# Even spacing of the row-max searches in an exact-softmax attention kernel, and the shift row sent through DRAM

### What does this kernel compute?

```python
th, ph, g = (conv1x1(x, w) for w in (w_theta, w_phi, w_g))       # (8, 64, 4096), from 512 channels
lat = softmax(th^T ph) @ g                                        # 4096 x 4096 scores for each image
sa_out = gamma_sa * conv1x1(lat, w_o) + x
enc = conv1x1(sa_out, w_theta)
lat2 = softmax(enc^T concepts^T) @ concepts                       # 256 concepts
out = gamma_moca * conv1x1(lat2, w_o) + sa_out
```

### What does the change do?

In a steady block each key tile has one search matmul: tiles 0 to 21 hold searches 10 to 31 of the next block, tiles 22 to 31 searches 0 to 9 of the block after that. The first block of a batch has all 32 of the next block in tiles 0 to 21 (some tiles two), then the ten; the last but one has 22. The shift row is made by VectorE, which negates the maxima, and two transfers: to a DRAM scratch, and back as a row of 512 elements of 4 bytes to partition 64. Only the first block of each batch keeps the four matmuls and ScalarE's copy.

```diff
+EARLY = 10
+def search_plan(first, late):
+    plan = [[] for _ in range(KEYTILES)]
+    due = KEYTILES - EARLY
+    for t in range(due):
+        lo, hi = (t * SEARCHES // due, (t + 1) * SEARCHES // due) if first else (t + EARLY, t + EARLY + 1)
+        plan[t] = [(1, i) for i in range(lo, hi)]
+    if not late:
+        for t in range(due, KEYTILES):
+            plan[t] = [(2, t - due)]
+    return plan
...
# SyncE
+            def load_shift_row(b, j):
+                done = counted(b * (BLOCKS - 1) + j)
+                sp.wait_ge(top_ready, done)
+                sp.dma_start(shift_store[j % 2, :, :], raw(neg_max[:, :])).then_inc(shift_stored, 16)
+                sp.wait_ge(shift_stored, counted(16 * done))
+                row = raw(queries_shift[64:65, j % 2, :]).rearrange("a (s p) -> a s p", s=SUBS)
+                sp.dma_start(row, shift_load[j % 2:j % 2 + 1, :, :], allow_slow_non_contiguous=True)\
+                  .then_inc(row_loaded[j % 2], 16)
...
                 if j < BLOCKS - 2:
                     load_next(b, j)
+                if j < BLOCKS - 1:
+                    load_shift_row(b, j + 1)
                 if side >= 1:
                     store_clat(b - 1, j)
...
# ScalarE
-                    if t == SHIFT_STEP + LEAD - 1 and not last:
-                        copy_shift(b, j + 1, 1 - parity)
...
# VectorE
+            def negate_max(b, j):
+                done = b * (BLOCKS - 1) + j
+                dve.wait_ge(row_max_ready, b * BLOCKS + j + 1)
+                if not (isinstance(done, int) and done == 1):
+                    dve.wait_ge(shift_stored, 16 * (done - 1))
+                nc.vector.tensor_scalar(neg_max[:, :], raw(row_max[:, :]), -1.0, None, ALU.mult).then_inc(top_ready, 1)
...
+                        for ahead, i in plan[t]:
+                            if ahead == 2 and i == 0:
+                                dve.wait_ge(row_max_ready, n + 2)
+                            take_max((n + ahead) * SEARCHES + i, tile_max[:, i % SUBS, i // SUBS:i // SUBS + 1],
                                      max_bank[i % 2])
+                            if i == SEARCHES - 1:
+                                finish_max(n + 1)
+                    if not last and t == KEYTILES - EARLY:
+                        negate_max(b, j + 1)
...
# TensorE
+                def planned(ahead, i):
+                    searched = 1 - parity if ahead == 1 else parity
+                    if i == 0:
+                        pe.wait_ge(search_q_loaded[searched], 16 * (b * (BLOCKS // 2) + (j + ahead) // 2 + 1))
+                    search(kb + ahead, searched, i)
...
-                        if t == SHIFT_STEP:
-                            shift_row(kb + 1)
+                    if not last and plan[t]:
+                        planned(*plan[t][0])
                     ahead = t + LEAD
...
-                            pe.wait_ge(shift_taken, kb + 2)
+                            pe.wait_ge(row_loaded[1 - parity],
+                                       16 * (b * (BLOCKS // 2 - parity) + (j + 2 - parity) // 2))
```

More of the change, by code:

```diff
@@ L29 @@
 SEARCHES = BLOCKS * SUBS
-SHIFT_STEP = 27
-SEARCHED = [min(SEARCHES, -(-(t + 1) * SEARCHES // 26)) for t in range(KEYTILES)]
+EARLY = 10
[9 more added lines that the diff above has]
+    return plan
 SETUP_STEPS = 6
@@ L65, in attention_kernel @@
     clat_dram = nc.dram_tensor("clat_scratch", (BATCH, PIXELS * LATENT), fp32).ap()
+    shift_dram = nc.dram_tensor("shift_scratch", (2, BLOCK), fp32).ap()
+    shift_store = shift_dram.rearrange("a (p s) -> a p s", s=SUBS)
+    shift_load = shift_dram.rearrange("a (p s) -> a s p", s=SUBS)
     lat_store = lat_dram.rearrange("b (j s p c) -> b j p s c", j=BLOCKS, s=SUBS, p=PART)
@@ L111, in attention_kernel @@
         row_max = sb("row_max", [PART, SUBS], fp32r)
+        neg_max = sb("neg_max", [PART, SUBS], fp32r)
         probs = sb("probs", [PART, NE, BLOCK])
@@ L167, in attention_kernel @@
         shift_loaded = [sem(f"shift_loaded{i}") for i in range(2)]
+        top_ready, shift_stored = sem("top_ready"), sem("shift_stored")
+        row_loaded = [sem(f"row_loaded{i}") for i in range(2)]
         sums_copied, sums_turned = sem("sums_copied"), sem("sums_turned")
@@ L233, in batch @@
                 attend(b, 0, 0, side, first=True)
-                with loop(0, (BLOCKS - 2) // 2) as pair:
+                with loop(0, (BLOCKS - 4) // 2) as pair:
                     attend(b, 2 * pair + 1, 1, side)
                     attend(b, 2 * pair + 2, 0, side)
+                with loop((BLOCKS - 4) // 2, (BLOCKS - 2) // 2) as pair:
+                    attend(b, 2 * pair + 1, 1, side)
+                    attend(b, 2 * pair + 2, 0, side, late=True)
                 attend(b, BLOCKS - 1, 1, side, last=True)
@@ L483, in mix_low_step, with attend @@
                                         raw(lane.mix_split[64:128, :]), ALU.subtract).then_inc(mix_low, 1)
-            def attend(b, j, parity, side, first=False, last=False):
+            def attend(b, j, parity, side, first=False, last=False, late=False):
                 n = b * BLOCKS + j
@@ L559, in copy_shift @@
             def copy_shift(b, j, parity):
-                act.wait_ge(shift_ready, b * BLOCKS + j + 1)
+                act.wait_ge(shift_ready, b + 1)
                 nc.scalar.activation(queries_shift[64:65, parity, :], max_bank[0][0:1, :], ACT.Copy)\
@@ L807, in attend @@
                     finish_max(n)
-                done = 0
+                plan = search_plan(first, late)
                 for t in range(KEYTILES):
                     if not last:
-                        for i in range(done, SEARCHED[t]):
-                            take_max((n + 1) * SEARCHES + i, tile_max[:, i % SUBS, i // SUBS:i // SUBS + 1],
+                        for ahead, i in plan[t]:
+                            if ahead == 2 and i == 0:
+                                dve.wait_ge(row_max_ready, n + 2)
+                            take_max((n + ahead) * SEARCHES + i, tile_max[:, i % SUBS, i // SUBS:i // SUBS + 1],
                                      max_bank[i % 2])
-                        if done < SEARCHES == SEARCHED[t]:
-                            finish_max(n + 1)
-                        done = SEARCHED[t]
+                            if i == SEARCHES - 1:
+                                finish_max(n + 1)
+                    if not last and t == KEYTILES - EARLY:
+                        negate_max(b, j + 1)
                     add_share(b, j, t - ADD_LAG)
@@ L1022, in attend @@
                     pe.wait_ge(shift_loaded[0], 16 * (b * (BLOCKS // 2) + 1))
-                    pe.wait_ge(shift_taken, kb + 1)
+                    pe.wait_ge(shift_taken, b + 1)
                     pe.wait_ge(values_ready, (b + 1) * BLOCKS + FIRST)
@@ L1050, in attend @@
                     if not last:
-                        for i in range(done + 1, SEARCHED[t]):
-                            search(kb + 1, 1 - parity, i)
-                        done = SEARCHED[t]
+                        for ahead, i in plan[t][1:]:
+                            planned(ahead, i)
                     if t % AV == AV - 1:
```

### Where does the old version spend its time?

One profiled execution on the slowest core, in us unless ns is written; L12 is line 12 of the kernel. 1 busy time (PEld: TensorE's weight loads), 2 busy tenths in 40 slices (PEclk: granted clock), 3 DMA queues, 4 the chain that ended last, 5 costly groups with the idle time before them and its releaser, 6 DMA issues.

```text
span 3720.8 us, 60161 instructions
## 1 busy us (share of the span) xinstructions
PE 3496.1 (94%) x15304; PEld 2079.9 (56%) x15304; DVE 2235.9 (60%) x3567; ACT 1815.4 (49%) x3073; POOL 2285.8 (61%) x1732
## 2 busy tenths in 40 slices
PE   6999999999999989999899999999999999999974
PEld 5555565556555565555655556555565556555542
DVE  6666366654666556664666646666466665666543
ACT  4444454445545555454554445454455545544531
POOL 2666556664666737777466665776556665666732
PEclk9999999999999999999999999999999999999986
DMA  4000120002222242222422223222232224122278
GB/s 136 11 13 8 45 69 21 20 16 91 83 71 74 69 134 64 70 70 69 128 77 76 76 73 104 77 76 73 93 106 75 76 63 121 50 77 71 66 233 266
DMA packets 215667, 296.93 MB, mean 80 GB/s; under 512 B 79537, under 2 KB 80049, under 8 KB 215473
## 3 DMA queue, kind: packets, MB, share of 16 engines
q1 hardware_dynamic: 215472, 294.70, 26.6%
HBM read 185.60 MB, written 83.89 MB: 72 GB/s over the span
## 4 chain that ended last, share of the span: by engine, by line
PE 79%; DVE 9%; issue 6%; ACT 2%; DMA 2%; POOL 1%; DVEq 0%; ACTq 0%; SPq 0%; POOLq 0%
PE sum_bank L1061 25%; PE max_bank L874 12%; PE score_bank L939 11%; PE score_bank L941 10%; DVE tile_max L712 6%; PE score_bank L904 4%; PE side_bank L904 3%; PE side_bank L992 3%; ACT probs L576 1%; PE side_bank L1007 1%; PE side_bank L952 1%; PE side_bank L892 1%; PE side_bank L954 1%; PE side_bank L1009 1%; DVE cqueries L778 1%
## 5 line engine op out<-in xcount | busy, mean ns | idle before, releaser
L463 POOL TENSOR_TENSOR pool_total<-pool_total,probs 128x512 f32<-128x512 f32 x1408 | 1808.1, 1284 | 737.9 <-ACT probs L576 660.6
L712 DVE TENSOR_REDUCE tile_max<-max_bank 128x1 f32<-128x512 f32 (+1 forms) x1920 | 1295.7, 689 | 869.9 <-PE max_bank L874 837.2
L576 ACT ACTIVATE probs<-score_bank 128x512 f32<-128x512 f32 x2048 | 1203.6, 599 | 1074.1 <-PE score_bank L941 1038.9
L1061 PE MATMUL sum_bank<-probs,values 128*64 128x512 f32 x4096 | 935.4, 598 | 0.0
L939 PE MATMUL score_bank<-queries,keys_high 128*128 (+1 forms) x2048 | 859.8, 420 | 43.7 <-ACT probs L576 30.8
L874 PE MATMUL max_bank<-keys_high,search_q 128*128 128x512 f32 x1792 | 815.7, 456 | 17.2 <-DVE tile_max L712 1.6
L941 PE MATMUL score_bank<-queries_shift,keys_low 128*128 128x512 f32 x2048 | 815.6, 398 | 0.0
L1061 PEld LDWEIGHTS sum_bank<-probs,values 128*64 128x64 f32 x4096 | 271.2, 136 | 531.4 <-issue 473.0
L874 PEld LDWEIGHTS max_bank<-keys_high,search_q 128*128 128x128 f32 x1792 | 338.9, 189 | 359.2 <-DVE tile_max L712 160.0
L939 PEld LDWEIGHTS score_bank<-queries,keys_high 128*128 128x128 f32 x2048 | 390.6, 191 | 225.2 <-ACT probs L576 114.1
L941 PEld LDWEIGHTS score_bank<-queries_shift,keys_low 128*128 128x128 f32 x2048 | 390.3, 191 | 71.7 <-issue 3.3
(11 more groups left out here) (158 smaller groups left out, 3206.6 us busy)
## 6 DMA issues: line engine op xcount, KB each, us to landing
x_in<-in_x SPq DMA_DIRECT2D x64, 1024.0 KB, 5.7
resid<-in_x SPq DMA_DIRECT2D x56, 1024.0 KB, 5.5
out<-resid SPq DMA_DIRECT2D x56, 1024.0 KB, 4.4
search_q<-queries SPq DMA_DIRECT2D x64, 256.0 KB, 3.0
lat_in<-lat_scratch SPq DMA_DIRECT2D x120, 128.0 KB, 3.1
mix_in<-lat_scratch SPq DMA_DIRECT2D x112, 128.0 KB, 3.2
mix_in<-clat_scratch SPq DMA_DIRECT2D x112, 128.0 KB, 3.3
queries_shift<-queries SPq DMA_DIRECT2D x64, 128.0 KB, 4.4
```

The costliest lines, as they stand in the source:

```text
L463: nc.gpsimd.tensor_tensor(pool_total[:, :], pool_total[:, :], probs[:, t % NE, :], ALU.add)\
L576: nc.scalar.activation(probs[:, t % NE, :], score_bank[t % 2][:, :], ACT.Exp).then_inc(probs_ready, 1)
L712: nc.vector.reduce_max(out, searched[:, :], AX.X).then_inc(max_taken, 1)
L1061: mm(sum_bank[half, :], values[:, u, :], probs[:, u % NE, :], start=u < 2, stop=u >= KEYTILES - 2).then_inc(probs_used, 1)
```

### How long did it take before?

| | before |
|---|---|
| median of three runs | 3722.34 us |
| profiled execution, its span | 3722.62 us, 3720.8 us |
| PE busy | 3496.1 us (94%) |
| VectorE, ScalarE, GpSimd busy | 60%, 49%, 61% |
| search matmuls (L874) | 1792 in loops, 815.7 us busy |
| search reductions (L712) | 1920, 689 ns each |
| shift row (L882) | 256 matmuls |

### What did the forecast say?

The prediction took TensorE to bound the kernel where the change acts. From 3722 us it added 36 for longer blocks of the third batch and later and took off 19 for gains elsewhere: 3739 us, range 3665 to 3800.

### What happened to the run time?

Run time went up by 2.6%.

| | before | after |
|---|---|---|
| median | 3723.28 us (4 runs) | 3817.73 us (4 runs, 3814.59 to 3823.22) |
| ratio, 95% interval | | 1.0255 (1.0238 to 1.0273) |
| span of the profiled execution | 3720.8 us | 3812.8 us |
| mean granted clock of TensorE | 0.975 | 0.965 |

A forecast was written before the change was run, and what follows sets the result against it.

The forecast's parts named there:

- the term of 1.0 us a block: Steady blocks of the third batch and later: each 1.0 us longer, six batches of six blocks, 36 us.
- a lateness of 1.5 us: At tile 22: the search-query load lands at 1614.4 us, the search begins at 1612.89, so 1.5 us too early.
- six blocks a batch: Third batch and later: six blocks in each of six batches take 1.0 us longer, 36 us.
- The gain of even spacing: Weight loads idle behind the search bank's reduction, 2.6 us a block: spreading the searches gives back some 1.2 us.
- the 14 blocks of the first two batches: Blocks without a mix: they gain about 1 us each; with six late blocks, 18 to 20 us back.
- The row through DRAM: The shift row's two transfers start after tile 22's reduction and should land before tile 29.
- The strongest way to the other side: Search-query load lands in time, all 56 blocks gain 1.2 us, about 3655 us; chance of faster by over 0.2%: 0.32.

### Why was the prediction wrong in its size?

**The direction held, and so did the wait; its cost per block was put too small.** The forecast was 3739 us, and the kernel took 3817.73. The change made TensorE need the search queries of two blocks ahead at tile 22, and SyncE issued their load behind four mix loads, which wait for GpSimd. That wait, with the lower clock that followed it in more than half of the cases, is the main cause of the measured 94 us: the 30 blocks that have it grew by 90.5 us, and what the other blocks lost (59.2 us in the first blocks of the batches) and gained (55.2 us) nearly cancels. With the one load moved ahead of the mix loads, and the rest of the change kept, the kernel took 3711.15 us instead of 3817.73; with the wait alone added to three blocks of each batch of the kernel before, it took 3750.71 us beside 3724.85.

**The step that failed: the term of 1.0 us a block, 36 us in all.** In the profile the blocks with the wait are 3.0 us longer on the mean (90.5 us over 30 blocks). Two things are in that. First the wait itself: where the clock stayed full, a block took 49.79 us, against 47.70 with the load moved, so it costs 2.1 us a block, 63 us over 30. The prediction had read a lateness of 1.5 us from the trace, said that time won ahead of tile 22 would lengthen it, and yet put the block at 1.0. Second, and left out altogether: the clock. In 17 of the 30 blocks the granted clock fell to its lower level, 1.2 GHz, after the wait; around one of them it was 0.52 of full over a stretch of 3.4 us. Those blocks took 51.63 us, 1.84 more than the 13 others, 31 us over 17; some 0.24 of the 1.84 is a longer wait, the rest goes with the clock. The two together are 94 us, and moving the load took 94 us off these blocks. The Trainium skill, in "TensorE: Matmul & The Clock Gate", section "HAM oscillation — how this bites in real kernels", describes this pattern: TensorE waits for a transfer, its clock is halved, and the next piece of work starts at half rate. The trace agrees in 17 of 30 blocks: behind the four longest waits (2.6 to 3.0 us without a matmul) the clock fell each time, behind the other 26 (1.7 to 2.3 us) 13 times.

**The number of blocks.** The prediction counted six blocks a batch. Block 0 shows no such wait: it has 32 searches in 22 tiles, so that its tile 22 comes later. In batch 3 the load was issued at 1416.01 us, and tile 22's search began at 1420.35, later than the 3.0 us that such a load takes to land. So it was five a batch, 30 in all.

**The gain of even spacing: 1.2 us a block forecast, 0.1 us measured in the blocks with the output step.** With the load moved these blocks take 47.70 us against 47.82 before. Over three blocks the waits for the search bank fell from 7.9 us to 3.1, but those for ScalarE's exponentials rose from 2.1 to 4.8, and 3.0 us of waiting for VectorE's residual sums came in, as six more reductions share the last ten tiles with them. The freed time turned into other waits. In the 14 blocks of the first two batches behind their first, without the output step, the gain was larger than forecast: 34.7 us, not 14, of which 9.7 came in two blocks that have ten searches fewer. Block 6 of batches 2 to 7 gained 20.5 us in all, but in part because it too has ten searches fewer.

**What was not counted: the first block of a batch.** It carries ten searches more, and with its projection it grew by 59.2 us over the eight batches. Moving the load left 55.6 us of that. At 0.23 us between one matmul and the next, ten searches are 2.3 us of TensorE, 18 us over eight batches. The idle time of the weight loads in these eight stretches rose by another 27 us, from 253 to 280. In it, the waits for a search bank behind VectorE's reduction grew from 26.7 to 52.4 us, while those for ScalarE's exponentials fell from 24.0 to 10.2: ten tiles hold two searches now, where six did before. Another 13.0 us is new: at the start of batches 3 to 6, where the batch loop starts over, the weight loads of the row-total turn (L996) waited for nothing that the profile names, 2.6 to 4.0 us each; the kernel before has no such wait there. The Trainium skill, "Runtime: NRT & Kernel Launch", section "Instruction fetch mechanics", says that a taken branch to code outside the present window stops an engine until the code is fetched. The changed kernel has one more pair of block bodies in its batch loop, so this would fit, but no run here took that pair away by itself: the cause stays open. What is left of the 59.2 us, some 14 us, no row accounts for; the granted clock of these stretches was a little lower (0.94 to 0.97 before, 0.93 to 0.96 after), which may be part of it.

**The row through DRAM.** Forecast to land in time, and it did: no wait of TensorE for it is listed in any profile, and the store that the load waits for landed 1.4 us after its issue.

**The strongest way to the other side**, the load in time and 1.2 us gained in 56 blocks for 3655 us, did not come true. With the load moved ahead of the mix loads the kernel reached only 3711 us: in its profile the blocks behind the first ones gained 59 us together, near the forecast 67, but the first blocks of the batches lost 55.6.

### What carries over to other kernels?

When work is moved ahead of the point where it was first needed, move its load as well: look in the issuing engine's order for what the load stands behind, and for what those entries wait. Price a short wait of a busy TensorE with the clock it may lose behind it, from the trace of a like wait, not with the wait alone. And spreading work evenly pays only as far as no other engine on the chain is nearly as full: read which wait is the next longest before counting the gain.

### What did the runs show that was not expected?

- Waits of almost one length had two outcomes: behind 1.81 us without a matmul (block 3 of batch 3) the granted clock fell and the block took 51.41 us, behind 1.91 us (the block ahead of it) it stayed full and the block took 49.76. All five in batch 7 kept it.
- A transfer of 512 single elements of 4 bytes to one partition took SyncE 0.71 us to issue, against 0.52 us for the 256 KB of search queries, and held nothing up.
